# Stores and loads moved between queues, and a sigmoid written as a tanh, in a two-layer kernel on eight cores

### What is the reference?

```python
# layer 0: linear attention on xn = layernorm(x), then a gate
s = ((concat(l2norm(xn@Wq) @ we, l2norm(xn@Wk) @ wr)) @ Wc + bc) @ Wo + bo
g = silu(fp4_linear(silu(fp4_linear(xn, w_gate)) * fp4_linear(xn, w_up), w_down))
x = x + s * g                       # fp4_linear rounds both operands in blocks of 16
# layer 1: recurrence (HGRN), then a mixture of 8 experts, top 2
i_raw, f_raw = conv4(xn @ Wi), conv4(xn @ Wf)
f = sigmoid(f_raw)
i = silu(i_raw) * (1 - f)
h[t] = f[t] * h[t-1] + i[t]
o = h * rsqrt(mean(h * h) + 1e-5) * g_norm_weight * silu(xn @ Wg)
x = x + (o @ Wo) * silu(experts(xn))
```

### Which lines change?

In the attention stage the stores of `vst` and `s_t` leave SyncE's queue; ScalarE issues them after the copy that fills the buffer, and the load of `x` moves from the second to the third unit of a tile. The load of `wdT` now stands ahead of the first two `s_load` pairs (each 512 KB of `s` and 512 KB of `x`). In layer 1 the store of the gated product (`og_store`) comes after the expert stores and the weight loads of its step. The bf16 copies of layer 1's weights (`wim_scr`) are issued every sixth unit of the attention stage. Sigmoid becomes t = tanh(f/2): VectorE forms (t - 1) * silu(i), which is minus twice the old product, and makes f = 0.5 t + 0.5 with one more instruction for each step; the factor 2 is taken out by the constants 0.25/D and -0.5. In the tail the first gathers run two tiles ahead and not four.

```diff
--- before.py
+++ after.py
@@ -386,16 +386,6 @@
             wt(e, "u_round", i - R + 1)
             e.dma_start(out=ubuf[i % R][:, 0:width(i)], in_=src).then_inc(sm("w_ld%d" % (i % R)), 16)
 
-
-        def v_store(i):
-            if units[i][0] != "V":
-                return
-            _, a, b = units[i]
-            v, n = v_no(i), HB[b][1] // 128
-            e.wait_ge(sm("tj_out"), jn[("u", i)] + 1)
-            e.dma_start(out=blocks(wd_scr[:, :], D)[:, 8 * b:8 * b + n, 128 * a:128 * (a + 1)],
-                        in_=blocks(vst[:, 0:128 * n])).then_inc(sm("vst_st"), 16)
-
         def x_load(n):
             t = n % NT
             e.dma_start(out=XB[n % 2], in_=pin["xin"][128 * t:128 * (t + 1), :]).then_inc(sm("x_ld%d" % (n % 2)), 16)
@@ -416,18 +406,10 @@
         for t in range(NT):
             for k, i in enumerate(units_of(t)):
                 unit_load(i - 1 + R)
-                v_store(i - 2)
-                if k == 1:
+                if k == 2:
                     if t + 2 < NT:
                         e.wait_ge(sm("xnbf_full"), t + 3)
                     x_load(t + 4) if t + 4 < NT + 2 else None
-                if k == 2 and t >= 1:
-                    e.wait_ge(sm("s_full"), 2 * t)
-                    e.dma_start(out=s_scr[128 * (t - 1):128 * t, :], in_=s_t[:]).then_inc(sm("s_st"), 16)
-        e.wait_ge(sm("s_full"), 2 * NT)
-        e.dma_start(out=s_scr[128 * (NT - 1):128 * NT, :], in_=s_t[:]).then_inc(sm("s_st"), 16)
-        for i in range(NWA - 2, NWA):
-            v_store(i)
         e.wait_ge(sm("s_st"), 16 * NT)
 
         def s_load(t):
@@ -449,10 +431,10 @@
             e.wait_ge(sm("xn1_full"), t + 1)
             e.dma_start(out=xn1r_scr[128 * t:128 * (t + 1), :], in_=xn1b[:]).then_inc(sm("xn1r_st"), 16)
 
+        e.wait_ge(sm("vst_st"), 16 * NV)
+        e.dma_start(out=wdT[:], in_=wd_scr[:, :]).then_inc(sm("wdT_ld"), 16)
         s_load(0)
         s_load(1)
-        e.wait_ge(sm("vst_st"), 16 * NV)
-        e.dma_start(out=wdT[:], in_=wd_scr[:, :]).then_inc(sm("wdT_ld"), 16)
         for t in range(NT):
             if t + 2 < NT:
                 e.wait_ge(sm("x_nrm"), t + 1)
@@ -521,14 +503,14 @@
 
         for m in range(EM0 + EMN):
             for g, w in PARTS:
-                if w == 0:
-                    og_store(5 * m + g - 2)
                 b = block_after(m, g, w)
                 if b is not None:
                     y_half(2 * b)
                     y_half(2 * b + 1)
                 if g == 4:
                     wim_load(m + 1, w)
+                if w == (2 if g > 0 else 1):
+                    og_store(5 * m + g - 2)
         for k in (5 * (EM0 + EMN) - 2, 5 * (EM0 + EMN) - 1):
             og_store(k)
         for i in range(3):
@@ -621,6 +603,16 @@
                     wt(e, "d_mm", 2 * (a - HR + 1))
                     dst = blocks(hqT[a % HR][:, HB[b][0]:HB[b][0] + w])
             e.activation(out=dst, in_=blocks(src[:, 0:w]), func=AF.Copy).then_inc(sm("tj_out"), 1)
+            if what == "u" and units[i][0] == "V":
+                v_store(i, n)
+
+
+        def v_store(i, n):
+            _, a, b = units[i]
+            w = HB[b][1] // 128
+            e.wait_ge(sm("tj_out"), n + 1)
+            e.dma_start(out=blocks(wd_scr[:, :], D)[:, 8 * b:8 * b + w, 128 * a:128 * (a + 1)],
+                        in_=blocks(vst[:, 0:128 * w])).then_inc(sm("vst_st"), 16)
 
         def q_square(t):
             for n in range(2):
@@ -648,6 +640,9 @@
             e.wait_ge(sm("s_mm"), 2 * t + n + 1)
             wt(e, "s_st", 16 * t)
             e.activation(out=s_t[:, 512 * n:512 * (n + 1)], in_=pp[5][:], func=AF.Copy).then_inc(sm("s_full"), 1)
+            if n == 1:
+                e.wait_ge(sm("s_full"), 2 * (t + 1))
+                e.dma_start(out=s_scr[128 * t:128 * (t + 1), :], in_=s_t[:]).then_inc(sm("s_st"), 16)
 
         unit_cut(0)
         unit_cut(1)
@@ -864,7 +859,7 @@
             e.wait_ge(sm("conv_i"), 3 * (k + 1))
             e.activation(out=ci[k % 3][:, 0:gn], in_=ci[k % 3][:, 0:gn], func=AF.Silu).then_inc(sm("i_silu"), 1)
             e.wait_ge(sm("conv_f"), 3 * (k + 1))
-            e.activation(out=cf[k % 2][:, 0:gn], in_=cf[k % 2][:, 0:gn], func=AF.Sigmoid).then_inc(sm("f_sig"), 1)
+            e.activation(out=cf[k % 2][:, 0:gn], in_=cf[k % 2][:, 0:gn], func=AF.Tanh, scale=0.5).then_inc(sm("f_tanh"), 1)
 
         def h_square(k):
             if k % 5 > 0:
@@ -1108,10 +1103,14 @@
         def gate_scan(k):
             gn = GRL[k % 5][1]
             e.wait_ge(sm("i_silu"), k + 1)
-            e.wait_ge(sm("f_sig"), k + 1)
+            e.wait_ge(sm("f_tanh"), k + 1)
             e.scalar_tensor_tensor(out=ci[k % 3][:, 0:gn], in0=cf[k % 2][:, 0:gn], scalar=-1.0,
                                    in1=ci[k % 3][:, 0:gn], op0=ALU.add, op1=ALU.mult).then_inc(sm("gate"), 1)
+
             e.wait_ge(sm("gate"), k + 1)
+            e.tensor_scalar(out=cf[k % 2][:, 0:gn], in0=cf[k % 2][:, 0:gn], scalar1=0.5, scalar2=0.5, op0=ALU.mult,
+                            op1=ALU.add).then_inc(sm("f_sig"), 1)
+            e.wait_ge(sm("f_sig"), k + 1)
             if k % 5 == 0:
                 init = 0.0
             else:
@@ -1241,7 +1240,7 @@
                         in1=al_l[:, :].unsqueeze(2).broadcast_to([128, NC, NB]),
                         op=ALU.mult).then_inc(sm("rt_in"), 1)
         e.wait_ge(sm("conv_ld"), 48)
-        inc(e.tensor_scalar(out=ngnw[:], in0=gnw_sb[:], scalar1=-1.0, scalar2=None, op0=ALU.mult))
+        inc(e.tensor_scalar(out=ngnw[:], in0=gnw_sb[:], scalar1=-0.5, scalar2=None, op0=ALU.mult))
 
 
         def row_tables():
@@ -1266,7 +1265,7 @@
         gate_scan(5 * KC - 1)
         gated(5 * KC - 1)
         e.wait_ge(sm("rms_mm"), 4 * KC)
-        e.tensor_scalar(out=rmsv[:], in0=pp[3][:, 0:NTM], scalar1=1.0 / D, scalar2=1e-5, op0=ALU.mult,
+        e.tensor_scalar(out=rmsv[:], in0=pp[3][:, 0:NTM], scalar1=0.25 / D, scalar2=1e-5, op0=ALU.mult,
                         op1=ALU.add).then_inc(sm("rms_ms"), 1)
         e.wait_ge(sm("rms_sd"), 1)
         e.reciprocal(out=rmsv[:], in_=rmsv[:]).then_inc(sm("rms_ms"), 1)
@@ -1315,8 +1314,8 @@
             kind, a, b = units[i]
             unit_scale(i)
 
-            if kind == "X" and 2 <= a < 2 + KC:
-                m = a - 2
+            if i % 6 == 0 and 12 <= i < 12 + 6 * KC:
+                m = i // 6 - 2
                 e.dma_start(out=wim_scr[128 * m:128 * (m + 1), :],
                             in_=pin["Wifg"][128 * m:128 * (m + 1), :]).then_inc(sm("wimc_st"), 16)
             if (kind == "X" and a >= 4) or (kind == "H" and b == 0 and a + 2 >= NT):
@@ -1386,13 +1385,13 @@
                                  compute_op=(ALU.add if c == 1 else ALU.bypass)).then_inc(
                                      sm("y%d_ld%d" % (c + 1, T % 4)), 16)
 
-        for T in range(4):
+        for T in range(2):
             pair(T, 0)
         for T in range(NTM):
             if T == 6:
                 e.dma_start(out=wo1[:], in_=pin["Wo1"][:]).then_inc(sm("wo1_ld"), 16)
             pair(T, 1)
-            pair(T + 4, 0)
+            pair(T + 2, 0)
         for T in range(NTM):
             at_ = acc[:, D * T:D * (T + 1)]
             e.wait_ge(sm("y_mul"), 2 * (T + 1))
```

### Where does the old version spend its time?

One profiled execution on the slowest core, in us unless ns is written; L12 is line 12 of the kernel. 1 busy time (PEld: TensorE's weight loads), 2 busy tenths in 40 slices (PEclk: granted clock), 3 DMA queues, 4 the chain that ended last, 5 costly groups with the idle time before them and its releaser, 6 DMA issues.

```text
span 1763.4 us, 26920 instructions; the slowest of 8 cores (1728.0 to 1763.4 us)
## 1 busy us (share of the span) xinstructions
PE 1340.3 (76%) x7721; PEld 672.4 (38%) x7721; DVE 1129.8 (64%) x1911; ACT 1100.6 (62%) x1495; POOL 473.5 (27%) x306
## 2 busy tenths in 40 slices
PE   1266667766764589999999999756567999995767
PEld 1133333433332245544455554323223444442323
DVE  5588898888885467777777765428574333333853
ACT  3456677667665346657677675335687777765970
POOL 2212222222221123433434342230001111115435
PEclk8588888889886789999999999878788999997889
DMA  9513333334533611432412213349953343438957
GB/s 191 144 60 108 99 108 117 102 104 125 150 108 102 219 37 43 117 110 78 138 61 84 96 61 89 104 122 157 173 120 108 129 138 134 136 126 257 264 150 266
DMA packets 109537, 222.05 MB, mean 126 GB/s; under 512 B 45748, under 2 KB 52292, under 8 KB 108372
## 3 DMA queue, kind: packets, MB, share of 16 engines
q1 hardware_dynamic: 91508, 161.58, 28.3%
q0 software_dynamic: 17888, 58.76, 16.8%
HBM read 188.63 MB, written 69.73 MB: 147 GB/s over the span
## 4 chain that ended last, share of the span: by engine, by line
PE 44%; ACT 14%; DVE 12%; DMA 11%; issue 11%; POOL 2%; SPq 2%; another core or an unknown queue 1%; ACTq 1%; DVEq 0%; POOLq 0%
PE pp L1668 7%; PE pp L1557 7%; PE pp L1541 7%; PE pp L1543 7%; PE pp L1464 6%; PE pp L1624 4%; DMA xbuf<-xin 3%; PE pp L1434 2%; DMA ubuf<-wg_nat 2%; DVE uam L982 2%; DMA xbuf<-x_scr 2%; ACT ubig L567 2%; DVE qss L1036 2%; DMA wim<-wim_scr 2%; ACT L867 1%
## 5 line engine op out<-in xcount | busy, mean ns | idle before, releaser
L1303 POOL TENSOR_TENSOR ubig<-ubig,usc 128x1024 bf16<-128x1024 bf16 (+1 forms) x136 | 251.3, 1848 | 801.6 <-DVE ubig L1008 801.6
L1541 PE MATMUL pp<-wgT,xqT 128*128 128x512 bf16 (+1 forms) x816 | 295.9, 371 | 1.3 <-ACT xqT L623 1.3
L1543 PE MATMUL pp<-wuT,xqT 128*128 128x512 bf16 (+1 forms) x816 | 295.6, 370 | 0.0
L1624 PE MATMUL pp<-xn1T,wim 128*128 128x512 bf16 (+1 forms) x784 | 180.4, 387 | 66.4 <-DMA wim<-wim_scr 36.8
L982 DVE TENSOR_REDUCE uam<-ubuf 128x64 f32<-128x1024 f32 (+1 forms) x136 | 158.6, 1166 | 106.5 <-ACT ubuf L733 40.6
L1434 PE MATMUL pp<-ident,ubig 128*128 128x128 bf16 x1038 | 92.2, 240 | 175.3 <-POOL ubig L1303 109.5
L567 ACT ACTIVATE ubig<-ubuf 128x1024 f16<-128x1024 bf16 (+1 forms) x136 | 138.1, 1015 | 121.0 <-DVE ubuf L1004 118.3
L1557 PE MATMUL pp<-wdT,hqT 128*128 128x512 bf16 x748 | 170.7, 385 | 0.0
L1004 DVE TENSOR_TENSOR ubuf<-ubuf,uam 128x1024 f32<-128x1024 f32 (+1 forms) x136 | 157.9, 1161 | 0.1
L1434 PEld LDWEIGHTS pp<-ident,ubig 128*128 128x128 bf16 x1038 | 74.7, 108 | 199.6 <-issue 187.9
L1668 PE MATMUL pp<-weE,xbuf 128*128 x624 | 149.4, 383 | 0.0
(11 more groups left out here) (233 smaller groups left out, 2520.7 us busy)
## 6 DMA issues: line engine op xcount, KB each, us to landing
y_scr<-xbuf SPq DMA_DIRECT2D x78, 256.0 KB
xbuf<-xin SPq DMA_DIRECT2D x34, 512.0 KB, 5.6
weE<-WeE POOLq DMA_DIRECT2D x8, 2048.0 KB, 69.3
ubuf<-wg_nat SPq DMA_DIRECT2D x22, 512.0 KB, 4.6
ubuf<-wu_nat SPq DMA_DIRECT2D x22, 512.0 KB, 4.0
s_scr<-s_t SPq DMA_DIRECT2D x17, 512.0 KB, 3.0
s_b<-s_scr SPq DMA_DIRECT2D x17, 512.0 KB, 4.5
xr<-xin SPq DMA_DIRECT2D x17, 512.0 KB, 5.9
```

Of the source, the lines that this page charges most:

```text
L1303: e.tensor_tensor(out=out, in0=out, in1=each16(usc[r], nb), op=ALU.mult).then_inc(sm("u_full"), 1)
L1541: e.matmul(pp[2 * (s % GP)][:, 0:n], lhs, wgT[:, IFF * k + o:IFF * k + o + n], start=(k == 0), stop=(k == KC - 1))
L1543: ins = e.matmul(pp[2 * (s % GP) + 1][:, 0:n], lhs, wuT[:, IFF * k + o:IFF * k + o + n], start=(k == 0), stop=(k == KC - 1))
L1624: ins = e.matmul(pp[w][:, 0:gn], wm[:, 128 * c:128 * (c + 1)], xn1T[:, TP * c + go:TP * c + go + gn], start=(c == 0), stop=(c == KC - 1))
```

### What were the times without the change?

| quantity | value |
|---|---|
| time, median of 3 runs (lowest to highest) | 1761.09 us (1759.03 to 1763.22) |
| the profiled execution: its time | 1765.0 us |
| the profiled execution: span of the slowest core, and of the other cores | 1763.4 us; 1728.0 to 1746.8 us |
| busy share: TensorE, VectorE, ScalarE, GpSimd | 76%, 64%, 62%, 27% |
| attention, 100 to 500 us: TensorE, VectorE, ScalarE | 68%, 87%, 70% |
| FFN of layer 0, 600 to 1100 us: TensorE, VectorE | 96%, 71%; granted TensorE clock 0.99 |
| layer 1 before the experts, 1200 to 1280 us: TensorE, VectorE, ScalarE | 60%, 69%, 66%; DMA share 1.07 |
| layer 1 with experts, 1400 to 1560 us: TensorE, VectorE, ScalarE | 97%, 34%, 74%; granted TensorE clock 1.00 |

### Faster or slower?

New time over old: 0.9939, so faster.

The changed kernel takes 1750.79 us (median of 9 runs, 1749.23 to 1757.48) against 1763.22 us of the kernel before beside it: a ratio of 0.9939, with a 95% interval of 0.9925 to 0.9952. It is faster, by 0.6%, where 3.1% was forecast; with 2% as the least that is called faster it counts as "same", to which the prediction gave 0.03, and 1750.79 us lies outside the range of 1668 to 1738 us. The profiled execution took 1750.23 us; its slowest core is core 1, with a span of 1748.4 us.

What follows compares the result with a forecast made beforehand. Limits: VectorE (87% busy) waiting for weight blocks in attention, TensorE in the FFN (96%) and expert steps (97%), table loads in layer 1's other steps. Sum: 1761 - 36 + 6 - 5 - 20 = 1706 us, range 1668 to 1738.

Steps and rivals of the forecast that it cites:

- the tail, which the prediction called unchanged: End of the kernel: the tail was forecast to take the same time, with no term in the sum.
- The attention stage was to gain 36 us: Attention stage: with the stores on ScalarE (70% busy), weight loads go out early and 36 us are gained.
- VectorE's 50.5 us of waits for weight blocks: Attention stage: VectorE, 87% busy, waits most for the next weight block, 20.9 + 14.9 + 14.7 us in ten waits.
- pay for 41 issues: Attention stage: ScalarE's cost for issuing the moved stores, counted within the 36 us gained.
- its rival: Tanh needs its own table (+10 us), ScalarE held about 1 us per store loses the 36, x load costs 6: 1777 us.
- The x load behind `wdT` was to lose 6 us: Start of layer 0's FFN: 2 MB of s and x now also stand ahead of the third x load, adding 6 us.
- The copies out of layer 0's FFN: 5 us forecast: Layer 0's FFN: the later x load of 6.93 us no longer runs against the copies moved away, minus 5 us.
- Layer 1: 20 us forecast: Layer 1: table loads vanish, 64 us of them on or beside the chain in 25 non-expert steps; 20 us gained.
- tanh shares silu's table: Layer 1: tanh needs no table of its own, so the two loads per step, 1283 ns each, vanish.
- VectorE becomes the limit: Layer 1, the 25 steps without experts: VectorE bounds the step once the table loads are gone.
- the bound of 692 ns: Layer 1: VectorE's one extra instruction costs at most the 692 ns of the gate product.

### Why was the prediction wrong: a store that stopped ScalarE, and gathers that GpSimd had to wait for?

The direction was right, the size was not: 1706 us (1668 to 1738) were forecast, 1750.8 us came. The main cause is the store of the transposed `w_down` blocks (from the buffer `vst`) on ScalarE's queue. With that store alone given back to SyncE, the changed kernel takes 1731.9 us. The second cause is the tail, which the prediction called unchanged: with the first gathers alone four tiles ahead again it takes 1736.8 us. With both it takes 1724.9 us, 0.9774 of the kernel before, and lies in the range. (The stretches below are means over the eight cores, from one execution of each kernel.)

**The attention stage was to gain 36 us; it lost 13.4.** The weight blocks for VectorE were to come early once the stores had left SyncE's queue, and ScalarE was to pay little for issuing them. This is the step that failed, in two places: up to the first copy into `vst` 4.5 us were won, from the first to the last copy 17.9 us lost.

- *The gain was mis-sized.* VectorE's 50.5 us of waits for weight blocks were summed over 40 to 600 us and read as one stage. By windows (core 3), 16.7 us fall before 100 us, among the transfers of the start; they are 16.7 us after the change too (core 1). The other 11.3 us fall after 390 us, and 22.5 us between 100 and 390 us. There the loads did come earlier, and the wait changed its owner. On core 1 from 100 to 390 us, before:

```profile
DVE uam L982 <- DMA ubuf<-wu_nat: 12.1, 3, 4.8
DVE uam L982 <- DMA ubuf<-wg_nat: 3.1, 1, 3.1
DVE ubuf L992 <- ACT ubuf L570: 2.8, 5, 0.9
DVE uam L982 <- DMA ubuf<-wd_nat: 2.6, 1, 2.6
```

  and changed:

```profile
DVE ubuf L987 <- ACT ubuf L552: 11.6, 16, 1.4
DVE uam L977 <- DMA ubuf<-wu_nat: 3.3, 1, 3.3
```

  The waits for transfers fall by 14.5 us (17.8 to 3.3), the waits for ScalarE's rounding step rise by 8.8 us, VectorE is busy 263.7 of 290 us and not 258.3, and the stretch up to the first `w_down` block ends 4.5 us earlier on the mean of the cores. From 40 to 600 us on this core the waits for weight blocks fall from 45.9 to 20.0 us, and two waits for ScalarE rise, from 6.0 to 31.7 us (rounding) and from 3.8 to 22.4 us (a square root). Even with the `vst` store back on SyncE the stage up to the last copy into `vst` is only 7.8 us shorter than before: without its cost, too, the gain is far from 36 us.
- *The cost was left out where it fell.* The prediction let ScalarE "pay for 41 issues" within the 36 us; its rival let ScalarE be held about 1 us by each store, which would give the 36 us back, and that was the right mechanism. (The rival's 1777 us leave out the 5 us of the FFN, and its other condition, that tanh needs a table of its own, did not hold.) ScalarE waits for its own copy, issues, and goes on 0.61 us after the copy's end; and `vst` is one buffer, so the next copy stands until the store has landed. ScalarE's waits for its own copy come to 10.0 us on the mean core (none before), its waits for the landing to 21.1 us (14.2 before). SyncE had issued the store ahead of the x load and the loads after it, which its own wait for the copy held back, and the store landed in 2.6 us (median; 5.0 us at most). Issued by ScalarE, it shares the transfer engines with whatever SyncE has just issued: on core 1 it took 7.34 us behind an x load, 14.38 us with one of GpSimd's weight copies beside both, 2.75 us with neither. The stretch from the first to the last copy into `vst` went from 170.6 to 188.5 us. With the store back on SyncE it is 168.2 us, with GpSimd's weight copies issued before this stretch 184.0 us, with the x load one unit earlier 180.1 us (cores 4 to 7): the move to ScalarE is the cause, the neighbours set only how much each store waits. The Trainium skill, page DMA: Bandwidth & Descriptors, section "Issuing engines are not separate DMA queues", says that transfers of all issuers interleave on the same engines and that issuing from several saves only sequencer time. This trace agrees: the 32 stores that ScalarE issued just behind an x load landed in 4.7 to 14.4 us. It adds the price on the issuer's side: here the time was ScalarE's, 0.6 us for each store. A second `vst` buffer, which would part the two costs directly, was not tried. The stores of the attention output, the other 17 of the 41, were not given back alone either.

**The x load behind `wdT` was to lose 6 us; it lost nothing.** The premise was misread: the 2 MB of `s` and `x` stood ahead of this load before as well (issued at 572.57 to 574.06 us, `wdT` at 574.82, the x load at 575.51, core 3), and the change only puts `wdT` ahead of them. The x load took 21.99 us (core 1) and not 24.54, and the step from the last `vst` copy to the first down matmul is 82.0 us (82.8 before). `wdT` itself (the `w_down` blocks, brought back from DRAM) landed in 18.1 us, 24.0 before (means of the cores).

**The copies out of layer 0's FFN: 5 us forecast, 6.8 us measured** between the first and the last down matmul. The number is near, the reason given is not borne out: the x loads were to land sooner without GpSimd's copies beside them, but they land in 7.2 us (median of all cores) in both kernels, though they left the chain. What fell is TensorE's wait for the blocks that GpSimd scales, from 22.0 to 15.4 us on the mean core, with TensorE busy 481.3 us in both. This edit was not undone alone, so which part of the change did it stays open.

**Layer 1: 20 us forecast, 26.1 us measured up to the tail, and 16.5 us given back in it.** That tanh shares silu's table was right: of 80 loads of the gates, 1283 ns each, one is left. The Trainium skill, page ScalarE: Activation LUTs, section "What ACT_TABLE_LOAD costs", gives about 1283 ns for a load, as measured here; the drain of about 1380 ns that it adds to each switch does not show, ScalarE being idle for 0.7 us in all before 40 of the loads. With sigmoid put back, this stretch is 14.5 us longer and the time 1764.7 us. The other 11.6 us are from something else; TensorE's wait for layer 1's weight loads, 39.7 us before and 25.7 us after, points to the store of the gated product that no longer stands ahead of them, which was not undone alone. That VectorE becomes the limit holds in part: on core 3 it is busy 83% from 1200 to 1280 us (69% before), but through layer 1 it still waits 115 us on the mean core for the tanh (130 us for the sigmoid). VectorE's extra instruction costs 427 ns, under the bound of 692 ns that was used. But the tail, which was to be unchanged, was not. GpSimd runs in program order and starts the final adds only behind its last gather, and with two tiles in hand the 32 gathers take 101.8 us and not 84.5 (85.4 us with four again). The last projection now starts 73.0 us after the first gather (83.5 before), 30 us ahead of the first add (102.8 us), so all that layer 1 won behind the first gather is swallowed. The last 4.2 us, from the first add to the end, are not explained by a run; the loads of `x_scr` in that stretch took 5.5 us (median of all cores), 4.6 before.

### What carries over to other kernels?

Before a store moves to an engine that computes, price two things on that engine: the wait for its own result ahead of the issue, and the time until the buffer is free when the store has to share the transfer engines. Look, too, at what is issued just ahead of it: in one program a store's wait also holds back the loads that would get in its way. Sum a wait by stage, not over the run, and ask what the waiting engine would wait for next. Where one engine issues gathers and then works in program order, how far ahead they run sets when that work can start, and it can hide a gain in front of it.

### What was not expected of the hardware?

The same 256 KB store of a `w_down` block (256 bytes in a row) lands in 2.7 us (median, core 1), but in 7.34 us when an x load of 512 KB was issued 0.24 us before it on the other queue, and in 14.38 us with a copying transfer of GpSimd's beside both. Issued 0.47 us ahead of the x load it landed in 3.12 us. And issuing a transfer right after the instruction that fills its buffer left ScalarE idle for at least 0.60 us, each time.
